# The PSUM copies of a weight quantization stage, moved from VectorE to ScalarE

## What was changed

The four copies of each tile from PSUM to the staging tile are issued to ScalarE as an activation with the function Copy, in place of VectorE's tensor_copy. They count on ScalarE's semaphore, and the marks that the transposes and the stores wait for carry their semaphore with them. The place of the copies in the order of the program is the same.

```diff
@@ emit_qtile_tr_only
                     if bank_free:
-                        w.append((s_v, bank_free[b4]))
+                        w.append(bank_free[b4])
@@ emit_qtile_evacs
             evw = [(s_mm, tr4[b4])] + (list(store_waits) if b4 == 0 else [])
-            p.op("vector", lambda v, b4=b4, bkk=bkk, tstg=tstg: v.tensor_copy(
+            p.op("scalar", lambda e, b4=b4, bkk=bkk, tstg=tstg: e.activation(
                 out=tstg[:, b4 * 512:(b4 + 1) * 512],
-                in_=ps[:, bkk * 512:bkk * 512 + 512]),
-                waits=evw, inc=(s_v, 1))
-            ev.append(s_v.count)
+                in_=ps[:, bkk * 512:bkk * 512 + 512],
+                func=AF.Copy, bias=0.0, scale=1.0),
+                waits=evw, inc=(s_s, 1))
+            ev.append((s_s, s_s.count))
         ssem, t_s = store_stream.load(dst_dma_fn(tstg),
-                                      waits=[(s_v, ev[-1])] + list(store_waits))
+                                      waits=[ev[-1]] + list(store_waits))
         return ev, (ssem, t_s)
```

## What the kernel has to compute

```python
def _quantize_mx(x, ebits, mfrac, emax_elem, max_norm):
    shp = x.shape
    xb = x.reshape(shp[:-1] + (shp[-1] // BLOCK, BLOCK))
    amax = jnp.max(jnp.abs(xb), axis=-1, keepdims=True)
    sexp = jnp.floor(jnp.log2(jnp.where(amax == 0, 1.0, amax))) - emax_elem
    sexp = jnp.clip(sexp, -SCALE_EMAX, SCALE_EMAX)
    scale = jnp.exp2(sexp)
    q = _quantize_elem(xb / scale, ebits, mfrac, max_norm) * scale
    return q.reshape(shp)

def _q_w(w):
    return _quantize_mx(w, 2, 1.0, 2.0, 6.0)

def _mx_linear(x, w):
    return jnp.einsum('bsh,oh->bso', _q_act(x), _q_w(w))

# h: layer-normed, modulated activations; w_gate, w_up (8192, 2048); w_down (2048, 8192)
gate = _mx_linear(h, w_gate)
up = _mx_linear(h, w_up)
out = _mx_linear(jax.nn.silu(gate) * up, w_down)
```

## Where the time went without the edit

| what | before |
|---|---|
| median time, slowest core | 21742.52 us |
| the profiled execution's own time | 21724.81 us |
| its span, slowest core (core 7) | 21723.1 us |
| all cores, spans | 21427.1 to 21723.1 us |
| TensorE (PE) busy | 10889.3 us, 50% |
| VectorE (DVE) busy | 9303.5 us, 43% |
| ScalarE (ACT) busy | 2402.4 us, 11% |
| between 9380 and 15980 us, about weight quantization: DVE busy | 5584.00 of 6600.00 us |
| the same stretch: ACT busy, PE busy | 990.59 us, 565.72 us |
| the copies at L944 (DVE, x768) | 680/691/697 ns (least, median, most) |
| loads of `M_qin`, 1024.0 KB | 7.7 to 8.0 us median to landing on the page |

### One profiled run, no edit

The page is one execution under the profiler, slowest core; times in us unless marked ns, Lnnn a source line. Parts: engine busy times, 40 slices in busy tenths (PEclk is TensorE's granted clock), DMA queues, the critical chain, the costliest instruction groups (busy, mean ns, idle before and its releaser), DMA issues.

```text
span 21723.1 us, 147797 instructions; the slowest of 8 cores (21427.1 to 21723.1 us)
## 1 busy us (share of the span) xinstructions
PE 10889.3 (50%) x45280; PEld 6667.4 (31%) x45280; DVE 9303.5 (43%) x18339; ACT 2402.4 (11%) x4377; POOL 1019.0 (5%) x1162
## 2 busy tenths in 40 slices
PE   8488786877877869820000000000025545545646
PEld 1255362543634613310000000000024335244344
DVE  0111101111011010078888888888864454454353
ACT  0000101001000010011111111111111111011010
POOL 0100000000000000000000000000001011000100
PEclk8687877888888889955555555555557777777778
DMA  5300010000100001211111111111113323422424
GB/s 190 112 31 31 18 45 16 31 31 18 45 20 29 33 23 60 70 44 47 47 42 46 47 47 47 47 41 46 47 50 77 84 70 79 96 63 71 108 63 101
DMA packets 814275, 1200.73 MB, mean 55 GB/s; under 512 B 20912, under 2 KB 676272, under 8 KB 758192
## 3 DMA queue, kind: packets, MB, share of 16 engines
q1 hardware_dynamic: 713616, 788.58, 12.6%
q0 software_dynamic: 99872, 402.69, 5.8%
HBM read 1023.42 MB, written 167.77 MB: 55 GB/s over the span
## 4 chain that ended last, share of the span: by engine, by line
PE 48%; issue 22%; DVE 16%; DMA 8%; ACT 5%; POOL 1%; DVEq 0%; ACTq 0%; SPq 0%; POOLq 0%
PE ps L494 14%; PE ps L549 6%; PE ps L525 5%; PE ps L642 4%; PE ps L1229 4%; PE ps L1234 4%; PE ps L1339 3%; DVE negm_col L532 3%; PE ps L930 3%; ACT M_Ebuf L539 2%; DVE Q_qy L868 2%; ACT Q_qc L872 2%; DMA M_qin<-wu 1%; DMA M_qin<-wg 1%; DMA M_qin<-wd 1%
## 5 line engine op out<-in xcount | busy, mean ns | idle before, releaser
L930 PE MATMUL ps<-ident,M_qin 128*128 128x128 f32 x3072 | 561.0, 369 | 6084.5 <-DVE M_qtstg L944 6022.2
L494 PE MATMUL ps<-M_hq,M_wqp 128*128 128x256 f32 x12288 | 3138.3, 427 | 404.2 <-DMA M_hq<-h_scr 404.2
L494 PEld LDWEIGHTS ps<-M_hq,M_wqp 128*128 128x128 f32 x12288 | 2671.4, 217 | 880.3 <-issue 416.6
L930 PEld LDWEIGHTS ps<-ident,M_qin 128*128 128x128 f32 x3072 | 540.9, 200 | 6104.4 <-issue 6104.4
L549 PE MATMUL ps<-M_Ebuf,zrec_col 128*1 128x512 f32 x2048 | 1402.9, 850 | 1333.2 <-DVE zrec_col L544 1333.2
L532 DVE TENSOR_REDUCE negm_col<-ps 128x1 f32<-128x2048 f32 x256 | 586.7, 2292 | 2356.4 <-PE ps L525 2356.4
L504 DVE COPY M_qkv<-ps 128x256 f32<-128x256 f32 x384 | 163.2, 425 | 3105.0 <-PE ps L494 3105.0
L872 ACT ACTIVATE Q_qc<-Q_qy,c_velt 128x512 f32<-128x512 f32 x1088 | 726.8, 714 | 4328.5 <-DVE Q_qy L868 4327.3
L539 ACT ACTIVATE M_Ebuf<-ps,negm_col 128x2048 f32<-128x2048 f32 x256 | 503.7, 1967 | 6169.7 <-DVE negm_col L535 6169.7
L1282 PE MATMUL ps<-ident,M_xT 128*128 128x128 f32 x1024 | 214.0, 374 | 1866.3 <-DVE M_interq L1293 932.4
L525 PE MATMUL ps<-M_qkv 128*128 128x512 f32 x2048 | 991.9, 629 | 27.3 <-DVE M_qkv L568 21.9
(11 more groups left out here) (171 smaller groups left out, 12585.4 us busy)
## 6 DMA issues: line engine op xcount, KB each, us to landing
M_hq<-h_scr POOLq DMA_DIRECT2D x64, 2048.0 KB, 9.1
M_wst<-wgqT_scr SPq DMA_DIRECT2D x128, 1024.0 KB, 6.6
M_wst<-wuqT_scr SPq DMA_DIRECT2D x128, 1024.0 KB, 10.3
M_slab<-wmod SPq DMA_DIRECT2D x96, 1024.0 KB, 4.9
M_qin<-wg SPq DMA_DIRECT2D x64, 1024.0 KB, 8.0
M_qin<-wu SPq DMA_DIRECT2D x64, 1024.0 KB, 8.0
M_qin<-wd SPq DMA_DIRECT2D x64, 1024.0 KB, 7.7
M_wqp<-wqkv SPq DMA_DIRECT2D x48, 1024.0 KB, 13.9
```

Source lines behind the costliest of these rows:

```text
L494: p.op("tensor", lambda e, slot=slot, kc=kc, bk=bk, par=ge % 2: e.matmul(bank(bk, 256), wqp[:, slot * 2048 + kc * 128:slot * 2048 + (kc + ...
L930: p.op("tensor", lambda e, idx=idx, bkk=bkk, tt_=tt_, srcbf=srcbf: e.matmul(ps[:, bkk * 512 + tt_ * 128:bkk * 512 + (tt_ + 1) * 128], srcb ...
```

## A guess before measuring

VectorE was taken to bound the time inside a pair, a serial chain between pairs. The head's 115 us and the odd store's 95 us sum to about 210 us, giving 21,530 us, between 21,400 and 21,660.

## Measured

Change in run time: -1.5%.

| | before | after |
|---|---|---|
| median time, slowest core | 21767.86 us (10 runs) | 21431.75 us (12 runs) |
| ratio, 95% interval | 1 | 0.9848, 0.9815 to 0.9881 |
| weight quantization, first reduction to last transpose, all cores | 6604 to 6704 us, median 6668 | 6343 to 6374 us, median 6365 |

The kernel became 1.5% faster, about 330 us (0.0152 of 21768). Weight quantization alone became 303 us shorter (the medians of the last row, one profiled execution each). In the profiled execution after, cores 0 to 3 had a lower clock than cores 4 to 7, so the rows after are those of core 7; the stage itself took 6361 to 6374 us on cores 4 to 7 and 6343 to 6372 us on the others.

The account below looks back on a forecast made before the run.

Parts of the forecast that it names:

- Direction and path: Weight quantization, 96 pairs: faster by about 210 us, 1%, through the serial chain between pairs, not VectorE's work inside them.
- The head: Start of a pair's transposes: first transpose waits for VectorE's last first-tile operation, not a copy; 1.2 us a pair, 115 us.
- The store beside the loads: Between pairs: odd tile's 0.5 MB store goes about 7 us earlier; up to 2.2 us, counted 1 us, 95 us in all.
- VectorE's work is not the gain: Inside a pair: eight copies leaving VectorE, 5.5 us a pair, gain nothing themselves, since they lie under the transposes.
- The way it might have ended slower: ScalarE's PSUM copies at 1.5 us each delay second-tile transposes about 3 us a pair: about 21,920 us; over 2% slower, chance 0.03.

## Review

### Why the prediction was right, and which term was too small

- **The sum and the range.** About 210 us faster was forecast, 21,530 us with a range from 21,400 to 21,660; measured were 21431.75 us and a ratio of 0.9848, about 330 us (259 to 403 us by its interval). Direction and path were right, and the time lies near the low edge of the range.
- **The main cause.** In weight quantization the serial chain between two pairs of tiles became 3.17 us shorter (69.53 to 66.36 us a pair), 304 us over 96 pairs. Two thirds of it, 1.99 us, are loads that arrive sooner (9.51 to 7.52 us from the last transpose to the reduction of the second loaded tile): the store of the second (odd) tile of the pair before, 0.5 MB, now goes 5 us before the first transpose, under the quantization, and has landed 0.3 us before that transpose (median), while the loads are issued 3.7 us after it. With all copies left on VectorE and only that store moved away from the loads, they became quicker by 2.02 us; with all copies on ScalarE and only the store put back beside the loads, they became 1.45 us slower again. The Trainium skill, "DMA: Bandwidth & Descriptors", section on queues, rings and completion order, says that a DMA engine goes round its queues packet by packet; the traces agree: from 6.0 to 7.5 us after the first transposes of the kernel before, summed over the pairs of core 7, 2988 packets of 8 KB of the loads and 2880 of 4 KB of the stores began. A 1 MB load landed in 4.9 us with no store beside a pair's loads, in 6.4 us with one and in 8.4 us with two (medians over all cores). That turn-taking is not the whole of it: without the odd tile's store the loads' first packet begins 1.3 us earlier (4.66 in place of 5.98 us after the first transpose), and why the store delays it by so much isn't shown.
- **The head.** The prediction had the first transpose start on VectorE's last operation for the first tile instead of behind a copy, 1.2 us sooner a pair, 115 us. It moved by 1.08 us (from 0.74 us behind VectorE's last operation to 0.34 us before its end), 104 us. The small miss is the hand-over: 0.26 us from the end of that operation to the transpose, where 0.14 us was taken, the hand-over from a copy in the kernel before.
- **The store beside the loads: the term that was mis-sized.** The prediction worked out that the odd tile's store, gone from beside the loads, is worth up to 2.2 us a pair (0.5 MB at the 3 MB in 13 us of that stretch), and then counted 1 us, because the loads also have a latency of their own. Measured were 1.99 us, 191 us in all: the bound by bytes came near and the discount had no row behind it. That it came so near may in part be luck, since the store also delays the loads' start, which the bound does not contain: put back beside the loads, but a quarter of a microsecond later than before, the same store cost 1.45 us. This term's miss of 96 us is all that the stage gained beyond the forecast (304 against 210 us; the head came out 11 us short and the quantization 9 us shorter). The rest, up to the 330 us of the ratio, is within its interval.
- **VectorE's work is not the gain.** It was forecast that the eight copies lie under the transposes and the waits for loads. On core 7 VectorE was busy 480 us less in the stage and the stage shrank by 278 us. That alone would not decide it; but with only the even tile's four copies on ScalarE a pair took 69.30 us (before 69.53: next to nothing gained), with only the odd tile's 66.46 us (all of it), though both relieve VectorE alike.
- **The way it might have ended slower** was ScalarE reading PSUM much more slowly than 0.72 us a copy. A copy took ScalarE 597 ns where VectorE took 691, less than the four transposes that fill a bank (0.73 us on average), and the second tile's transposes were held up no more than before: 5.83 us for all 32 in both kernels.

### What to carry to other kernels

When a copy moves to an engine that reaches it earlier in program order, look at what its end sets off: here the store behind the copy was worth twice the copy itself. In a chain that waits for a load, price every transfer that is in flight beside that load by its bytes at the rate of that stretch, without a discount that no row shows (here 2.2 us by bytes, 1.99 us measured), and try moving it under the compute first, even if no engine changes: holding back that one store, with every copy left on VectorE, gave 1.4 of the 3.17 us a pair. Where a kernel's whole time varies by a per cent, read the boundary itself from several cores, and trust a difference only where it is larger than the cores differ by: here the start of the transposes and the quantization were alike to 0.04 us a pair on all cores, and the wait for the loads differed by up to 1 us.

### What the runs showed of the hardware that was not expected

A store that GpSimd issues can hold up VectorE. Where a store was issued among the short operations after the reductions, the second operation of a pair at L815 (a tensor_scalar of 128x64) took 867 to 869 ns in place of 254 (medians on core 7), and the quantization 0.5 to 0.6 us a pair more. In 91 and 90 of the 96 pairs of the two kernels with such a store that operation was held, and ended within 0.03 us of the end of GpSimd's store instruction, which takes 1.15 us; it had started 0.28 us (median) after that instruction's start. L815 on core 7, 9500 to 15000 us (least, median, most ns), after the change and then with the even tile's store also held until both reductions:

```profile
L815 DVE TENSOR_SCALAR Q_qd<-Q_qd,c_round x166: 247/254/255, 9547.5 to 14988.2; 128x64 f32<-128x64 f32 x166
```
```profile
L815 DVE TENSOR_SCALAR Q_qd<-Q_qd,c_round x170: 247/666/887, 9517.6 to 14997.7; 128x64 f32<-128x64 f32 x170
```

With the change alone the odd tile's store is issued among tensor_tensor operations of 128x512 (L896 and L899), and these kept 685 ns. The Trainium skill, "SBUF — State Buffer", section on who interferes with whom, says that VectorE and GpSimd share a port pair that one of them takes for a whole instruction, that tensor_scalar can need it in a two-port mode, and that tensor_tensor has no such mode, though with two inputs in SBUF it contends with what GpSimd reads. The traces agree in what they show: tensor_scalar was held for about 0.6 us, tensor_tensor was not; which mode or port held it, no trace shows. So where under the quantization a store goes is worth half a microsecond a pair.
